# Two value products of cross attention as one of 224 columns, with four probability buffers

## The diff under test

Four probability buffers take the place of two, one for each group of a half. The value products of groups g and g + 1 become one product with 224 moving columns; it is issued behind score 8 (groups 0 and 1) and behind score 11 (groups 2 and 3), with the places in the written order moved to match. The memory comes from the experts' buffers TH, HG and GU, which now lie in buffers of sequence A's earlier stages (`big[0]`, `HT[0]`).

```diff
-A.first1.1 A.scores0.5 A.turn0.1 A.first1.2 A.values0.0 A.first1.3 A.scores0.6 A.first1.4 A.first1.5 A.scores0.7 A.scores0.8
-A.values0.1 A.first1.6 A.scores0.9 A.scores0.10 A.first1.7 A.first1.8 A.scores0.11 A.values0.2 A.turn1.0 A.first1.9 A.first1.10
-A.values0.3 A.first1.11 B.x2T A.first1.12 A.scores1.0 A.scores1.1 A.first1.13 B.xq0 A.scores1.2 A.first1.14 A.first1.15
+A.first1.1 A.scores0.5 A.turn0.1 A.first1.2 A.first1.3 A.scores0.6 A.first1.4 A.first1.5 A.scores0.7 A.scores0.8
+A.values0.0 A.first1.6 A.scores0.9 A.scores0.10 A.first1.7 A.first1.8 A.scores0.11 A.turn1.0 A.first1.9 A.first1.10
+A.values0.1 A.first1.11 B.x2T A.first1.12 A.scores1.0 A.scores1.1 A.first1.13 B.xq0 A.scores1.2 A.first1.14 A.first1.15
...
-        STAGE = sb("STAGE", [P, 2 * KC * G * S])
+        STAGE = sb("STAGE", [P, G * KC * G * S])
...
-        PT = [STAGE[0:KT, r * KC * G * S:(r + 1) * KC * G * S].rearrange("p (k q) -> p k q", k=KC)
-              for r in range(2)]
+        PT = STAGE[0:KT, :].rearrange("p (g k q) -> p g k q", g=G, k=KC)
...
-        TH = sb2("TH", [P, EC * S])
-        HG = sb2("HG", [P, EC * S])
-        GU = sb2("GU", [P, EC * S])
+        TH = [big[0][:, r * EC * S:(r + 1) * EC * S] for r in range(2)]
+        HG = [HT[0].rearrange("p f s -> p (f s)")[:, r * EC * S:(r + 1) * EC * S] for r in range(2)]
+        GU = [big[0][:, (2 + r) * EC * S:(3 + r) * EC * S] for r in range(2)]
...
-                        act.activation(PT[g % 2][:, kc, :], score_bank(u, c, k)[0:KT, 0:G * S], ACT.Exp).then_inc(pt_sb, 1)
+                        act.activation(PT[:, g, kc, :], score_bank(u, c, k)[0:KT, 0:G * S], ACT.Exp).then_inc(pt_sb, 1)
...
-                        if k >= KC and k % KC == KC - 1:
-                            g = k // KC - 1
-                            yield f"{AB[u]}.values{c}.{g}"
-                            pe.wait_ge(pt_sb, n * G * KC + (g + 1) * KC)
+                        if k >= KC and k % (2 * KC) == KC - 1:
+                            g = k // KC - 2
+                            yield f"{AB[u]}.values{c}.{g // 2}"
+                            pe.wait_ge(pt_sb, n * G * KC + (g + 2) * KC)
...
-                                    ins = pe.matmul(PM[rows_of[j], 3, g * S:(g + 1) * S], XV[u][:, kc, at:at + Q],
-                                                    PT[g % 2][:, kc, j * S:(j + 1) * S], start=(kc == 0), stop=(kc == KC - 1))
+                                    ins = pe.matmul(PM[rows_of[j], 3, g * S:(g + 2) * S].rearrange("p (g q) -> p g q", g=2), XV[u][:, kc, at:at + Q],
+                                                    PT[:, g:g + 2, kc, j * S:(j + 1) * S], start=(kc == 0), stop=(kc == KC - 1))
```

More of the change, by code:

```diff
@@ L141 @@
 A.scores0.0 A.scores0.1 A.first0.13 B.w2_2 A.scores0.2 A.first0.14 A.first0.15 B.w2_3 A.scores0.3 A.scores0.4 A.first1.0
-A.first1.1 A.scores0.5 A.turn0.1 A.first1.2 A.values0.0 A.first1.3 A.scores0.6 A.first1.4 A.first1.5 A.scores0.7 A.scores0.8
-A.values0.1 A.first1.6 A.scores0.9 A.scores0.10 A.first1.7 A.first1.8 A.scores0.11 A.values0.2 A.turn1.0 A.first1.9 A.first1.10
-A.values0.3 A.first1.11 B.x2T A.first1.12 A.scores1.0 A.scores1.1 A.first1.13 B.xq0 A.scores1.2 A.first1.14 A.first1.15
-A.scores1.3 B.xq1 A.scores1.4 A.scores1.5 A.out0 A.turn1.1 B.stack0 A.values1.0 A.scores1.6 A.scores1.7 B.first0.0 B.first0.1
@@ L146 @@
-A.scores1.8 A.values1.1 B.first0.2 B.first0.3 B.stack1 A.scores1.9 B.first0.4 B.first0.5 A.scores1.10 A.scores1.11 A.values1.2
-B.first0.6 B.first0.7 A.adT0 A.values1.3 B.first0.8 A.wp0 B.first0.9 B.turn0.0 A.out1 B.first0.10 B.first0.11 B.scores0.0
+A.first1.1 A.scores0.5 A.turn0.1 A.first1.2 A.first1.3 A.scores0.6 A.first1.4 A.first1.5 A.scores0.7 A.scores0.8
+A.values0.0 A.first1.6 A.scores0.9 A.scores0.10 A.first1.7 A.first1.8 A.scores0.11 A.turn1.0 A.first1.9 A.first1.10
+A.values0.1 A.first1.11 B.x2T A.first1.12 A.scores1.0 A.scores1.1 A.first1.13 B.xq0 A.scores1.2 A.first1.14 A.first1.15
@@ L148 @@
+A.scores1.3 B.xq1 A.scores1.4 A.scores1.5 A.out0 A.turn1.1 B.stack0 A.scores1.6 A.scores1.7 B.first0.0 B.first0.1
+A.scores1.8 A.values1.0 B.first0.2 B.first0.3 B.stack1 A.scores1.9 B.first0.4 B.first0.5 A.scores1.10 A.scores1.11 B.first0.6 B.first0.7 A.adT0 A.values1.1 B.first0.8 A.wp0 B.first0.9 B.turn0.0 A.out1 B.first0.10 B.first0.11 B.scores0.0
 B.scores0.1 idle1.0 B.scores0.2 B.scores0.3 B.first0.12 B.first0.13 B.first0.14 B.first0.15 A.adT1 B.scores0.4 B.scores0.5
-B.first1.0 A.wp1 B.turn0.1 B.first1.1 B.values0.0 B.first1.2 B.scores0.6 B.scores0.7 B.first1.3 B.first1.4 B.scores0.8 B.values0.1
@@ L150 @@
-A.h1T B.first1.5 B.scores0.9 B.first1.6 A.cqkv0 A.cqkv1 B.first1.7 B.scores0.10 B.first1.8 B.scores0.11 B.values0.2 B.turn1.0
-B.values0.3 A.kpT A.qpT B.first1.9 B.first1.10 B.scores1.0 B.scores1.1 A.cs0 B.scores1.2 B.scores1.3 A.cs1 A.cs2 B.first1.11
+B.first1.0 A.wp1 B.turn0.1 B.first1.1 B.first1.2 B.scores0.6 B.scores0.7 B.first1.3 B.first1.4 B.scores0.8 B.values0.0
+A.h1T B.first1.5 B.scores0.9 B.first1.6 A.cqkv0 A.cqkv1 B.first1.7 B.scores0.10 B.first1.8 B.scores0.11 B.turn1.0
+B.values0.1 A.kpT A.qpT B.first1.9 B.first1.10 B.scores1.0 B.scores1.1 A.cs0 B.scores1.2 B.scores1.3 A.cs1 A.cs2 B.first1.11
@@ L152 @@
 B.out0 A.cs3 A.cpT0 A.cpT1 B.scores1.4 B.first1.12 B.first1.13 A.cpT2 B.first1.14 B.first1.15 B.scores1.5 A.cpT3 B.turn1.1 A.cpv0
-A.cpv1 B.values1.0 B.scores1.6 A.cpvT B.scores1.7 B.scores1.8 B.values1.1 A.caT B.scores1.9 B.scores1.10 B.scores1.11 A.cwo B.adT0
-B.values1.2 B.values1.3 B.wp0 A.h2T B.out1 m0.up0 m0.up1 m0.up2 m0.up3 m1.up0 B.adT1 m1.up1 B.wp1 A.lg m1.up2 m1.up3 m0.down0
+A.cpv1 B.scores1.6 A.cpvT B.scores1.7 B.scores1.8 B.values1.0 A.caT B.scores1.9 B.scores1.10 B.scores1.11 A.cwo B.adT0
@@ L155 @@
+B.values1.1 B.wp0 A.h2T B.out1 m0.up0 m0.up1 m0.up2 m0.up3 m1.up0 B.adT1 m1.up1 B.wp1 A.lg m1.up2 m1.up3 m0.down0
 B.h1T m0.down1 B.cqkv0 B.cqkv1 m2.up0 m2.up1 m2.up2 B.kpT B.qpT m2.up3 B.cs0 B.cs1 m1.down0 B.cs2 m1.down1 B.cs3 B.cpT0 m3.up0
```

## What the kernel has to compute

```python
q = (query @ Wq.T).reshape(B, Nq, 2 * H, HD).transpose(0, 2, 1, 3)   # H = 16, HD = 8
k = (key_ @ Wk.T).reshape(B, Nk, 2 * H, HD).transpose(0, 2, 1, 3)
v = (value @ Wv.T).reshape(B, Nk, H, 2 * HD).transpose(0, 2, 1, 3)
q1, q2 = (q[:, :H], q[:, H:])
k1, k2 = (k[:, :H], k[:, H:])
a1 = _sdpa(q1, k1, v)            # softmax(q1 k1^T / sqrt(8)) v
a2 = _sdpa(q2, k2, v)
attn = a1 - lam * a2
...
for e in range(E):               # E = 8 experts, two of them kept for a row
    g = jax.nn.silu(h @ w1.T) * (h @ w3.T)
    out = out + jnp.einsum('tf,hf->th', g, w2[e]) * wfull[:, e:e + 1]
```

## The kernel as it stood

| what | value |
|---|---|
| time, median of 3 runs (range) | 226.7 us (225.33 to 226.83) |
| the profiled execution's own time | 225.35 us |
| its span on the slowest core (all cores) | 223.6 us (222.6 to 223.6) |
| TensorE matmul busy | 211.4 us, 95% |
| VectorE / ScalarE busy | 126.1 us, 56% / 97.7 us, 44% |
| value products, L1449: records, busy | 384, 12.3 us |
| chain that ended last: TensorE, issue, VectorE, ScalarE | 70%, 11%, 9%, 7% |
| granted TensorE clock of the cores | 0.995 to 1.0 |

### One profiled run, no edit

How to read it: one execution, slowest core, us unless ns; L and a number is a source line. 1 busy time by engine, 2 the same in 40 slices (tenths; PEclk the granted TensorE clock), 3 DMA queues, 4 the chain that set the end, 5 groups by cost and what they waited for, 6 DMA issues and landing times.

```text
span 223.6 us, 4129 instructions; the slowest of 8 cores (222.6 to 223.6 us)
## 1 busy us (share of the span) xinstructions
PE 211.4 (95%) x1611; PEld 173.1 (77%) x1611; DVE 126.1 (56%) x322; ACT 97.7 (44%) x228; POOL 38.6 (17%) x72
## 2 busy tenths in 40 slices
PE   6999999999999999799899899999999999999991
PEld 6776888988975777456457798697899999999980
DVE  1049551945778877997992574774442625252223
ACT  0745185037587897967898121492201010000000
POOL 8953020421002120212003412000200000000001
PEclk9999999999999999999999999999999999999999
DMA  4999840002599912500001704462700264361001
GB/s 117 228 323 284 213 110 3 1 0 56 136 219 280 302 68 76 205 4 0 3 1 19 265 3 133 148 213 106 248 1 3 57 224 144 141 207 75 3 0 41
DMA packets 9887, 26.05 MB, mean 117 GB/s; under 512 B 1870, under 2 KB 5906, under 8 KB 8332
## 3 DMA queue, kind: packets, MB, share of 16 engines
q1 hardware_dynamic: 9706, 25.40, 38.0%
q10 hardware_dynamic: 162, 0.39, 0.6%
HBM read 23.25 MB, written 0.23 MB: 105 GB/s over the span
## 4 chain that ended last, share of the span: by engine, by line
PE 70%; issue 11%; DVE 9%; ACT 7%; POOL 1%; POOLq 0%
PE psum L1185 34%; PE psum L1568 8%; PE psum L1436 5%; PE psum L1405 4%; PE psum L1358 3%; PE psum L1449 3%; ACT QS L738 3%; PE psum L1210 2%; DVE MX L973 2%; PE psum L1507 2%; PE psum L1194 2%; DVE sel L832 1%; PE psum L1486 1%; DVE SM L1075 1%; PE psum L1419 1%
## 5 line engine op out<-in xcount | busy, mean ns | idle before, releaser
L973 DVE TENSOR_REDUCE MX<-psum 112x1 f32<-112x375 f32 x64 | 33.2, 543 | 9.7 <-PE psum L1405 9.4
L760 ACT ACTIVATE TH<-psum 128x448 f32<-128x448 f32 x16 | 8.7, 543 | 55.6 <-PE psum L1185 55.6
L1157 DVE SCALAR_TENSOR_TENSOR HG<-TH,psum 128x448 f32<-128x448 f32 x16 | 9.9, 620 | 35.0 <-ACT TH L760 35.0
L1185 PE MATMUL psum<-H2T,FF_RAW 128*128 128x112 f32 (+1 forms) x192 | 28.0, 302 | 0.0
L1185 PEld LDWEIGHTS psum<-H2T,FF_RAW 128*128 128x128 f32 x192 | 26.9, 191 | 0.6 <-ACT H2T L803 0.3
L749 ACT ACTIVATE STAGE<-psum 125x448 f32<-125x448 f32 x48 | 23.7, 540 | 4.1 <-PE psum L1436 3.4
L1405 PE MATMUL psum<-KS,QS 128*112 128x376 f32 x64 | 22.9, 399 | 0.8 <-DVE MX L973 0.5
L1436 PE MATMUL psum<-QS,KS 128*125 128x448 f32 x48 | 17.6, 417 | 1.4 <-ACT QS L738 0.9
L1185 PE MATMUL psum<-H2T,LATE_RAW 128*128 128x112 f32 x128 | 15.5, 275 | 0.0
L1405 PEld LDWEIGHTS psum<-KS,QS 128*112 128x112 f32 x64 | 10.7, 176 | 6.0 <-DVE MX L973 3.4
L1185 PEld LDWEIGHTS psum<-H2T,LATE_RAW 128*128 128x128 f32 x128 | 15.2, 192 | 0.2
(11 more groups left out here) (214 smaller groups left out, 390.3 us busy)
## 6 DMA issues: line engine op xcount, KB each, us to landing
FF_RAW<-in_w13P SPq DMA_DIRECT2D x6, 1024.0 KB, 6.8
IN_RAW<-in_w13P SPq DMA_DIRECT2D x3, 1024.0 KB, 6.7
KS<-KHL SPq DMA_DIRECT2D x24, 94.0 KB, 2.7
LATE_RAW<-in_w13P SPq DMA_DIRECT2D x2, 1024.0 KB, 6.4
PD_RAW<-in_e_w2P SPq DMA_DIRECT2D x3, 512.0 KB, 7.9
KV_RAW<-in_e_w2P SPq DMA_DIRECT2D x3, 512.0 KB, 7.5
CTX_RAW<-in_e_w2P SPq DMA_DIRECT2D x3, 512.0 KB, 7.6
FF_RAW<-in_w1T SPq DMA_DIRECT2D x1, 1024.0 KB, 8.9
```

Of the source, the lines that this page charges most:

```text
L760: act.activation(TH[q % 2][:], PM[:, 2 * (q % 2), 0:EC * S], ACT.Tanh, scale=0.5).then_inc(tanh_sb, 1)
L973: dve.tensor_reduce(MX[:, G * g + j:G * g + j + 1], MB[u][c][h % 2][0:S, 0:SK], AX, ALU.max, negate=True).then_inc(mx, 1)
L1157: dve.scalar_tensor_tensor(HG[q % 2][:], TH[q % 2][:], 1.0, gate, ALU.add, ALU.mult).then_inc(hg_sb, 1)
L1185: ins = pe.matmul(o, l, r, start=(t == 0), stop=(t == len(parts) - 1))
```

## Forecast, written ahead of the run

From about 66 to 125 us, TensorE's work was taken as mostly the path. Saving 0.9 us, less 0.4 us of lost filler, partly evened by later blocks, gave net 0.5 us less: 226.2 us, range 224.2 to 228.0.

## Measured

Run time went up by 1.6%.

The changed kernel takes 229.77 us (median) against 226.7 us: the ratio is 1.0155, with a 95% interval of 1.0117 to 1.0192. Medians here are over all executions, and ratios leave out the slow ones (one of five of each kernel here, 250.1 and 261.5 us), so a ratio need not be the quotient of the two medians. The changed kernel is slower by about 1.5%, over the upper end of the range of 224.2 to 228.0 us. The profiled execution took 230.25 us.

A forecast was written before the change was run, and what follows sets the result against it.

The forecast's parts named there:

- columns and not products set the price of a block: Value products in the 66 to 125 us stretch: cost is 1.7 ns a column plus 0.20 us edge; merged pair about 1.3 us.
- seven pairs would each save 0.13 us on the path, 0.9 us in all: Value blocks standing apart: each pair goes from 1.42 to some 1.29 us in the chain; the eighth is already back to back.
- each lone block's 0.71 us: Value blocks: time that one block standing alone was taken to hold in the chain of waits, 1.42 us a pair.
- the lost filler costs 0.4 us in all: First value block of each half partly filled ScalarE's 1.43 us of copies; moving it later loses 0.4 us of the saving.
- later blocks would no longer delay the turns, and so even part of it: Later value blocks stop delaying the next half's turns of the maxima, offsetting part of the 0.4 us loss; no size given.
- the shared buffers cost nothing: Experts' buffers, now shared with earlier stages: no time cost, since their earlier users are done by then.
- The strongest way to the other side: At all four places the filler becomes idle time, 4 x 0.71 = 2.8 us, less 0.9 us saved: 228.6 us.

## Looking back

### Why the prediction was wrong

The main cause of the slower time is the place of the value blocks, not the product that was changed. Four blocks, those of group 0 in each half, had run while TensorE would have waited for ScalarE's 1.43 us of copies anyway. Merging needs both groups' probabilities, so this work moved behind score 8, where nothing covers it. Measured on one core at full clock, from ScalarE's first copies of the maxima to the experts' first product, the kernel with only groups 0 and 1 merged took 2.26 us longer than before, 0.56 us for each of the four halves. With only groups 2 and 3 merged it took 0.98 us longer; with both 3.21 us.

- **That columns and not products set the price of a block** was right. The prediction gave a merged pair about 1.3 us; it took 1.34 us, against 1.36 us for two blocks back to back. Splitting the products again at their new place made the core 0.12 us slower. The Trainium skill says in Perfetto Trace Analysis (Optimizing Tensor Performance, Matmuls) that larger matmuls are more efficient where they are possible. The trace agrees, and only just: 10.7 us busy on core 2 for 96 wide products, 10.9 us for 192 narrow ones at the same place.
- **That seven pairs would each save 0.13 us on the path, 0.9 us in all**, was the step that failed, with the premise under it that what TensorE spends is mostly on the path. It took each lone block's 0.71 us from the chain of waits and counted both blocks of a pair as on the path. Of the four blocks of group 0, those at 68.31 and 96.02 us aren't in that chain at all. Those at 80.86 and 116.78 us are, and were free too: the score behind each started 0.05 or 0.06 us after ScalarE's copies had ended, as it did in the other two halves. With two thirds of group 0's block left out in all halves, the kernel before took the same time (ratio 1.0005, 0.9981 to 1.0029), though TensorE had 1.5 us less to do.
- **That the lost filler costs 0.4 us in all** was the same mistake, and the largest term that was mis-sized: it cost 2.26 us. The row that told it was at hand: the scores behind the block still waited for ScalarE, so none of the block was on the path before, and all of its 336 columns were after. Put together, the prediction had about 0.1 us less for the four first pairs and 0.4 us less for the three second pairs that stood apart; measured were 2.26 and 0.98 us more.
- **That later blocks would no longer delay the turns, and so even part of it**, held in one place: with only groups 2 and 3 merged, the first turn for A's second half came 0.33 us earlier than before. But TensorE waited 0.32 us there for VectorE's split of the maxima, and the block's columns came right behind, so the next turn was 0.40 us late. Ahead of the first turn for B's second half the wait for the split grew from 0.20 to 0.91 us: group 2's block had stood in a wait there too. Merging groups 2 and 3 was a loss of 0.98 us in sum, of which 0.16 us, in A's second half, isn't explained.
- **That the shared buffers cost nothing** was right: with them alone the ratio was 1.0014 (0.9998 to 1.0030).
- **The strongest way to the other side** (four fillers lost whole, 2.8 us, less 0.9 us saved, 228.6 us) named the right mechanism. Its price was too high for each, since a block that joins another costs 0.56 us and not 0.71; the 0.9 us saved weren't there; and the second pairs' loss was missing. That 228.6 us comes near the 229.77 us measured is in part luck, as the price that was too high makes up for some of the other two.

The 3.2 us on a core at full clock are a ratio of 1.014, most of the 1.0155. Half clock on some cores comes on top: in two of the four executions compared, those of 229.8 and 230.3 us, the slowest core was at 227.8 and 228.3 us, while the two others ended at 226.8 us on their slowest core and took 228.6 and 228.7 us. In the profiled one (230.3 us) three cores had a stretch at half clock. On core 0 it began behind the emptied wait, and a merged block in it took 2.47 us for 1.34. Stretches of core 0 after (length, busy time of each engine, then the granted clock):

```profile
68.00:71.00 3.00, 2.22 (x10) 1.15 (x14) 2.97 (x8) 2.77 (x8) 0.61 (x3) 0.90 1.03 350
71.00:74.00 3.00, 3.00 (x27) 1.70 (x20) 0.28 (x2) 0.32 (x1) 0.50 (x1) 0.53 1.00 320
```

That the emptier wait brings the drops on is likely but not shown. In the profiled executions of the three kernels with that wait emptied (the changed one, the one with its products split again, the one with only groups 0 and 1 merged), the clock fell between 70 and 75 us on 4 of 24 cores; in those of the five kernels with the old block, a part of it or other work in the wait, on none of 40. Against it stands that on core 7 of the changed kernel the drop began at about 95.5 us, ahead of the emptied wait of that half, and that one core each of the two other kernels with the wait emptied fell at 11 to 16 us, long before the cross attention. And with five idle transposes in each of the four waits the time was still 229.02 us: three of its five executions had a core with a mean clock of 0.992 or 0.993 and a span up to 0.8 us over the usual 226.8. The kernel before has such cores at times too (0.989 to 0.991 in 4 of 29 executions).

TensorE's matmul busy share of 95% had suggested that any of its work is on the path. The Trainium skill warns in Perfetto Trace Analysis (Identifying the Most-Contended Engine) that matmul busy share is no good measure of how near TensorE is to its limit. The runs here point the same way: at 93 to 95% busy, 2.8 us of work added to the waits of the changed kernel moved the core's time by 0.03 us.

### What to carry to other kernels

Before a block of work is merged with another, ask of each of them on its own whether it is on the path: look at the instruction behind it, and if that one waits for another engine even with the block in front, the block is free where it stands and can cost its columns where it goes (here 0.56 us each). The chain of waits can list such a block all the same, so the test is when the next instruction's other condition was met, or a run with the block cut short. A merged operation can start only when its last input is there; so count what the earlier of the two covered in its old place, and set it against what merging saves.

### What the runs showed of the hardware

- A product of 32 weight columns over 224 moving columns, its moving operand in two pieces 1,344 elements apart and its output in a view of two, ran as fast per column as one over 112: 24 records in 1.34 us, against 48 in 1.36 us. Halving the weight loads gave no more than that 0.02 us, as they lay under the products in both.
- The granted clock fell to half, the lower of its two levels (1.2 for 2.4 GHz), once in the middle of the kernel on each of three of the eight cores of one execution, though TensorE's longest matmul idle time just ahead was 0.7 us. On core 0 it read 1.00 until 70 us, 0.50 from 71 to 73 us and 1.00 again from 74 us. TensorE had been busy there for 2.22 of the 3 us from 68 to 71 us, in which the drop began. The Trainium skill describes the clock in TensorE: Matmul & The Clock Gate (What's actually happening) as throttled unless activity releases it, and lists two states, of 1.2 and 2.4 GHz. The readings of 0.50 and 1.00 agree with these two. The drop cost core 0 about 1.6 us: from the first copies of the maxima to the experts' first product it took 69.62 us (59.82 to 129.44), where undisturbed core 2 took 68.06.
